# Graph block in four layers on one core: distance factors by one masked float32 product, layer-1 ReLU rounded in one pass, GRU difference on VectorE, another order of the steps

**Profiler page.** One profiled execution on the slowest core, in us unless ns is written; L12 is line 12 of the kernel. 1 busy time (PEld: TensorE's weight loads), 2 busy tenths in 40 slices (PEclk: granted clock), 3 DMA queues, 4 the chain that ended last, 5 costly groups with the idle time before them and its releaser, 6 DMA issues.

```text
span 1529.2 us, 19456 instructions
## 1 busy us (share of the span) xinstructions
PE 1327.8 (87%) x6882; PEld 1062.6 (69%) x6882; DVE 1029.2 (67%) x2290; ACT 836.4 (55%) x1361; POOL 303.9 (20%) x377
## 2 busy tenths in 40 slices
PE   4686988989889997989889898999979898899846
PEld 3565667876778676876678767886768757786536
DVE  4554568766687667766786766876788666865365
ACT  3423348654576546654486545764476554865246
POOL 1200223012221223112230123212240132201011
PEclk9897999999999999999999999999999999999957
DMA  9303523246125342156132461253331471321201
GB/s 300 57 1 124 144 50 69 77 142 176 27 71 158 99 116 56 56 166 166 27 80 78 146 165 28 70 179 96 97 70 54 153 188 19 70 83 47 65 31 60
DMA packets 54736, 147.54 MB, mean 96 GB/s; under 512 B 4720, under 2 KB 21232, under 8 KB 54512
## 3 DMA queue, kind: packets, MB, share of 16 engines
q1 hardware_dynamic: 45424, 112.75, 22.3%
q0 software_dynamic: 9216, 33.56, 12.2%
HBM read 142.09 MB, written 4.19 MB: 96 GB/s over the span
## 4 chain that ended last, share of the span: by engine, by line
PE 68%; DVE 14%; ACT 7%; issue 5%; POOL 3%; DMA 3%; SPq 0%; DVEq 0%; ACTq 0%; POOLq 0%
PE acc_q L1201 7%; PE acc_p L1029 7%; PE acc_p L1027 7%; PE acc_p L1028 7%; PE acc_q L1287 5%; PE tr_q L1027 5%; PE tr_q L1028 5%; PE tr_q L1029 5%; PE tr_q L1036 4%; PE tr_q L1194 2%; PE acc_p L1107 2%; DMA conv<-in_adj_t 2%; DVE stat L795 2%; PE acc_q L1027 2%; DVE ub L850 2%
## 5 line engine op out<-in xcount | busy, mean ns | idle before, releaser
L1027 PE MATMUL acc_p<-adj_hi,y_lo 128*128 128x512 f32 x512 | 207.2, 405 | 20.6 <-DVE adj_lo L823 20.6
L1029 PE MATMUL acc_p<-adj_hi,y_hi 128*128 128x512 f32 x512 | 202.2, 395 | 0.0
L1028 PE MATMUL acc_p<-adj_lo,y_hi 128*128 128x512 f32 x512 | 201.7, 394 | 0.0
L1287 PE MATMUL acc_q<-h,pt 128*128 128x128 f32 x1024 | 139.7, 284 | 6.9 <-ACT pt L717 6.9
L661 ACT ACTIVATE a_f<-tr_q 128x512 f32<-128x512 f32 x128 | 76.1, 594 | 115.8 <-PE tr_q L1194 115.8
L1287 PEld LDWEIGHTS acc_q<-h,pt 128*128 128x128 f32 x1024 | 130.0, 199 | 9.7 <-ACT pt L717 8.4
L927 DVE TENSOR_TENSOR a_f<-a_f,row_in 128x512 f32<-128x512 f32 x128 | 95.5, 756 | 59.9 <-ACT a_f L661 59.2
L1201 PE MATMUL acc_q<-a_f,msg 128*128 128x512 f32 x256 | 129.3, 591 | 0.0
L1027 PEld LDWEIGHTS acc_p<-adj_hi,y_lo 128*128 128x128 f32 x512 | 97.5, 191 | 39.4 <-issue 20.6
L1029 PEld LDWEIGHTS acc_p<-adj_hi,y_hi 128*128 128x128 f32 x512 | 97.2, 190 | 21.3
L1028 PEld LDWEIGHTS acc_p<-adj_lo,y_hi 128*128 128x128 f32 x512 | 97.5, 191 | 19.2
(11 more groups left out here) (249 smaller groups left out, 3157.6 us busy)
## 6 DMA issues: line engine op xcount, KB each, us to landing
adj_in<-in_adj_t SPq DMA_DIRECT2D x64, 512.0 KB, 6.7
conv<-in_adj_t POOLq DMA_DIRECT2D x64, 512.0 KB, 5.6
row_in<-in_adj_t SPq DMA_DIRECT2D x64, 512.0 KB, 3.9
row_in<-in_adj SPq DMA_DIRECT2D x64, 512.0 KB, 3.7
xb<-in_x SPq DMA_DIRECT2D x8, 512.0 KB, 8.9
out<-xb SPq DMA_DIRECT2D x16, 256.0 KB, 2.7
stage_w<-in_wpack SPq DMA_DIRECT2D x1, 1856.0 KB, 16.8
stage_c<-in_cpack SPq DMA_DIRECT2D x1, 832.0 KB, 7.2
```

The lines of the kernel that those rows point to most:

```text
L1027: pe.matmul(dst, l_lo, r_hi, start=first, stop=False)
L1028: pe.matmul(dst, l_hi, r_lo, start=False, stop=False)
L1029: return pe.matmul(dst, l_hi, r_hi, start=False, stop=last)
L1287: last = pe.matmul(acc_q[:, 0, ks(i % HB)], pt[:, n % 2, ks(j)], h3[:, ks(k)], start=k == 0, stop=k == NB - 1)
```

**Old kernel.**

- time, median of 3 runs: 1530.06 us (1523.31 to 1531.38)
- the profiled execution: its own time / its span: 1531.05 us / 1529.2 us
- mean granted TensorE clock: 0.959
- busy: PE: 1327.8 us (87%)
- busy: DVE: 1029.2 us (67%)
- busy: ACT: 836.4 us (55%)
- busy: POOL: 303.9 us (20%)
- chain that ended last: PE 68%, DVE 14%, ACT 7%, issue 5%, POOL 3%, DMA 3%

**Task.**

```python
h = maximum(layernorm(x), 0); x = x + layer0(h, adj)   # adj @ h, MLP with RMS norm and SiLU
h = maximum(layernorm(x), 0); x = x + layer1(h, adj)   # 3 hops with the row-normalised adj
h = maximum(layernorm(x), 0); x = x + layer2(h)        # below
h = maximum(layernorm(x), 0); x = x + layer3(h, adj)   # edge attention, softmax, product

def layer2(x):                                         # mask: adj
    xc = x.transpose
    x_conv = relu(bn2(conv17(relu(bn1(conv1(xc))))) + xc)
    s = x @ w_se.T + b_se                              # 3 numbers per node
    sq = sum(s * s)
    A = exp(-(sq_n + sq_m - 2 * s_n . s_m)) * mask     # 1024 x 1024
    x_nmp = A @ relu(x @ w_msg.T + b_msg)
    gi, gh = concat(x_conv, x_nmp) @ w_ih.T + b_ih, x @ w_hh.T + b_hh
    r, z = sigmoid(gi_r + gh_r), sigmoid(gi_z + gh_z)
    n = tanh(gi_n + r * gh_n)
    return (1 - z) * n + z * x
```

**Change tried.**

- `q_s`: the product with the pattern that turns the squares into the extra rows of the two factors is now one float32 product per half, made straight from the square, into the bank of that half; before it was two patterns, each on a hi and a lo part of the square. The rounding copy of the square (ACT) and its remainder (DVE) fall away. Two DVE instructions with a mask column per factor finish the factors; the factor 2 moves to the scale of the `Exp` in `q_ker`. `q_conv1` waits for other things accordingly.
- Layer 1's norm: ACT writes the ReLU straight into the rounded `y_hi`; DVE makes `y_lo` with a max. The ReLU with the weight of hop 0 (`p_acc`, h = 0) goes from ACT to DVE.
- GRU: POOL's `ht32` and its difference fall away; DVE makes the difference in two instructions, from `ht_hi` and then `ht_lo`.
- All numbers in `WHEN` and `LATER` are other ones: every engine's order of steps changes. The pattern is kept in `const`, not copied.

```diff
-    q += [("q_ht32",), ("q_nmp", 0, 0), ("q_nmp", 1, 0), ("q_nmp", 0, 1), ("q_nmp", 1, 1)]
+    q += [("q_nmp", 0, 0), ("q_nmp", 1, 0), ("q_nmp", 0, 1), ("q_nmp", 1, 1)]
...
 WHEN = [
-    7, 0, 0, 0, 0, 1, 8, 28, 71, 5, 21, 30, 56, 56, 136, 183, 212, 18, 18, 144, 150, 169, 169, 203, 169, 200,
+    114, 58, 71, 93, 93, 95, 159, 185, 309, 117, 158, 175, 180, 180, 217, 311, 379, 97, 100, 114, 122, 160, 184,
...
 # gpsimd
-            def q_ht32(b):
-                pool.wait_ge(*ker_done.at(b, 2 * NB))
-                pool.wait_ge(*ht_lo_ok.at(b, 2))
-                pool.tensor_tensor(ht32[:, :], ht_hi[:, :], ht_lo[:, :], ALU.add).then_inc(ht32_ok.sem, 1)
-            def q_gru(b, f, t):
...
-                pool.tensor_tensor(gates[f][:, 0, :], ht32[:, fs(f)], gates[f][:, 2, :], ALU.subtract).then_inc(gate_d.sem, 1)
...
 # scalar, ln and p_acc
-                    act.activation(hrow[:, fs(f)], hrow[:, fs(f)], ACT.Relu).then_inc(h1_ok.sem, 1)
-                    act.wait_ge(*h1_ok.at(b, f + 1))
-                    act.activation(y_hi[:, fs(f)], hrow[:, fs(f)], ACT.Copy).then_inc(y_hi_ok.sem, 1)
+                    act.activation(y_hi[:, fs(f)], hrow[:, fs(f)], ACT.Relu).then_inc(y_hi_ok.sem, 1)
-                    act.activation(hrow[:, fs(f)], hrow[:, fs(f)], ACT.Identity, scale=c_("hop", 0)).then_inc(w0_ok.sem, 1)
 # scalar, q_s and q_ker
-                    act.wait_ge(*ss_ok.at(b, f + 1))
-                    act.activation(ss_hi[:, fs(f)], tmp1[:, fs(f)], ACT.Copy).then_inc(ss_hi_ok.sem, 1)
-                    act.activation(a_f[s % SLOTS // 2][:, s % 2, :], tr_q[:, 0, :], ACT.Exp).then_inc(a_f_ok.sem, 1)
+                    act.activation(a_f[s % SLOTS // 2][:, s % 2, :], tr_q[:, 0, :], ACT.Exp, scale=2.0).then_inc(a_f_ok.sem, 1)
 # vector, ln, p_hop and p_acc
-                    dve.tensor_tensor(y_lo[:, fs(f)], hrow[:, fs(f)], y_hi[:, fs(f)], ALU.subtract).then_inc(y_lo_ok.sem, 1)
+                    dve.scalar_tensor_tensor(y_lo[:, fs(f)], hrow[:, fs(f)], 0.0, y_hi[:, fs(f)],
+                                             ALU.max, ALU.subtract).then_inc(y_lo_ok.sem, 1)
+                    if h == 1:
+                        dve.wait_ge(*deg_ch.at(b, 3))
+                    dve.tensor_scalar(hrow[:, fs(f)], hrow[:, fs(f)], 0.0, c_("hop", 0), ALU.max, ALU.mult).then_inc(w0_ok.sem, 1)
 # vector, q_s
-                    dve.tensor_tensor(ss_lo[:, fs(f)], tmp1[:, fs(f)], ss_hi[:, fs(f)], ALU.subtract).then_inc(ss_lo_ok.sem, 1)
...
-                    dve.tensor_tensor(tmp1[:, fs(f)], t1[:, fs(f)], early[0], ALU.add).then_inc(r32_ok.sem, 1)
-                    dve.scalar_tensor_tensor(tmp2[:, fs(f)], t1[:, fs(f)], 2.0, early[1], ALU.mult, ALU.add).then_inc(l32_ok.sem, 1)
+                    dve.scalar_tensor_tensor(tmp1[:, fs(f)], early[f], c_("mask", 0), t1[:, fs(f)], ALU.mult, ALU.add).then_inc(r32_ok.sem, 1)
+                    dve.scalar_tensor_tensor(tmp2[:, fs(f)], early[f], c_("mask", 1), t1[:, fs(f)], ALU.mult, ALU.add).then_inc(l32_ok.sem, 1)
 # vector, q_gru
+                    dve.wait_ge(*gate_n.at(b, f + 1))
+                    dve.tensor_tensor(g[:, 0, :], ht_hi[:, fs(f)], g[:, 2, :], ALU.subtract).then_inc(gate_d_hi.sem, 1)
+                    dve.wait_ge(*gate_d_hi.at(b, f + 1))
+                    dve.tensor_tensor(g[:, 0, :], g[:, 0, :], ht_lo[:, fs(f)], ALU.add).then_inc(gate_d.sem, 1)
 # tensor, q_s and q_conv1
-                    pe.wait_ge(*ss_lo_ok.at(b, f + 1))
...
-                    for dst, n in zip(early, (1, 0)):
-                        pe.matmul(dst, pat[:, n, :], ss_lo[:, fs(f)], start=True, stop=False)
-                        last = pe.matmul(dst, pat[:, n, :], ss_hi[:, fs(f)], start=False, stop=True)
-                    last.then_inc(rl_done.sem, 1)
+                    pe.wait_ge(*s_ok.at(b, f + 1))
+                    pe.wait_ge(*ss_ok.at(b, f + 1))
+                    pe.matmul(early[f], pat, tmp1[:, fs(f)], start=True, stop=True).then_inc(rl_done.sem, 1)
...
-                pe.wait_ge(*(s_ok.at(b, 1) if f == 0 else r32_ok.at(b, 2)))
-                    if f == 1:
+                    if f == 0:
+                        pe.wait_ge(*l32_ok.at(b, 1))
+                    else:
+                        pe.wait_ge(*c1_f_ok.at(b, 1))
```

More of the change, by code:

```diff
@@ L36 @@
 NV = HC + 1
[L39 to L43, removed]
+COLS = dict(bn1=(0, 4), bn2=(4, 4), bih=(8, 3), bhh=(11, 3), hop=(14, HOPS + 1), hop_b=(18, 1), eps=(19, 1), bse=(20, 1), mask=(21, 2))
+NCOL = 23
+C_KEPT = 2
+C_ROW, C_BMSG, C_B2, C_B1, C_RMS = 0, 1, 2, 3, 3 + HC
+N_CPACK = C_KEPT + 3 + 2 * HC
 class Signal:
@@ L83, in order @@
     q = [("q_ln", 2, f, t) for t in range(2) for f in range(2)] + [("q_ht", 0, f, t) for f in range(2) for t in range(2)]
[L84 to L87, removed]
+    q += [("q_s", 0, 0), ("q_s", 1, 0), ("q_s", 0, 1), ("q_s", 1, 1), ("q_s", 0, 2), ("q_s", 0, 3), ("q_s", 1, 2), ("q_s", 1, 3),
+          ("q_conv1", 0, 0), ("q_s", 0, 4), ("q_conv1", 0, 1), ("q_conv1", 1, 0), ("q_s", 1, 4), ("q_conv1", 1, 1),
+          ("q_msg", 0, 0), ("q_s", 0, 5), ("q_msg", 0, 1), ("q_s", 1, 5), ("q_msg", 1, 0), ("q_msg", 1, 1)]
     q += [("q_split", 0, 1), ("q_split", 1, 0), ("q_split", 0, 2), ("q_split", 2, 0), ("q_split", 1, 1), ("q_split", 1, 2),
@@ L128 @@
 WHEN = [
[17 rows of a table removed]
-LATER = dict(
-    tensor={53: 26, 58: 19, 64: 39, 70: 37, 76: 21, 82: 24, 86: 15, 89: 5, 94: 95, 108: 21, 111: 38, 120: 29,
[3 rows of a table removed]
[L152 to L155, removed]
[4 rows of a table removed]
-    gpsimd={23: 328},
-    sync={351: 149})
[17 rows of a table added]
+LATER = dict(
+    tensor={53: 57, 58: 59, 64: 51, 70: 50, 76: 39, 82: 20, 86: 15, 89: 14, 94: 11, 108: 29, 111: 27, 120: 27,
[4 rows of a table added]
+    vector={23: 14, 24: 14, 25: 3, 27: 3, 29: 9, 31: 9, 33: 9, 36: 11, 38: 11, 41: 11, 42: 14, 46: 26, 50: 36,
+        55: 35, 61: 48, 67: 33, 73: 36, 80: 32, 85: 18, 93: 7, 99: 6, 100: 4, 249: 77, 250: 60, 254: 41, 256:
+        38, 321: 13},
+    scalar={21: 15, 22: 2, 45: 61, 48: 64, 52: 66, 57: 52, 63: 33, 69: 41, 94: 11, 109: 8, 112: 6, 121: 21, 124:
+        2, 143: 12, 144: 10, 150: 2, 152: 2, 184: 13, 186: 16, 188: 30, 191: 38, 193: 38, 196: 57, 198: 50, 201:
+        48, 203: 37, 206: 37, 208: 28, 211: 44, 213: 45, 216: 45, 218: 65, 221: 62},
+    gpsimd={17: 42, 18: 46, 75: 11, 81: 25, 94: 68, 95: 29, 96: 33, 145: 35, 146: 49, 266: 7, 273: 38, 283: 43,
+        294: 44, 305: 40, 316: 9, 327: 4, 336: 28},
+    sync={348: 215})
 assert len(WHEN) == len(CHAIN)
@@ L194, in build @@
         w_32 = tile("w_32", [P, NV, P], F32)
-        const = tile("const", [P, P], F32)
+        const = tile("const", [P, C_KEPT, P], F32)
         eps_id = tile("eps_id", [P, P], F32)
@@ L199, in build @@
         ident_r = tile("ident_r", [P, P], F32R)
-        pat = tile("pat", [P, 2, P], F32R)
         row1 = tile("row1", [P, P], F32R)
@@ L256, in build @@
         a_f = [tile("a_f0", [P, 2, HALF], F32, at)]
-        ht32 = tile("ht32", [P, N], F32, at)
         prow[0] = tile("prow0", [P, N], F32, at)
@@ L284, in build @@
         stage_v = tile("stage_v", [P, 3, P], F32, at_q + 4 * 512)
-        stage_c = tile("stage_c", [P, N_CPACK - 1, P], F32, at_q + 7 * 512)
-        stage_sum = tile("stage_sum", [P, ODD, P], F32, at_q + (7 + N_CPACK - 1) * 512)
+        stage_c = tile("stage_c", [P, N_CPACK - C_KEPT, P], F32, at_q + 7 * 512)
+        stage_sum = tile("stage_sum", [P, ODD, P], F32, at_q + (7 + N_CPACK - C_KEPT) * 512)
         stat = [tile(f"stat{s}", [P, NB, 6], F32) for s in range(3)]
@@ L305, in build @@
         assert left >= 0, left
-        ident = const[:, :]
+        ident, pat = const[:, 0, :], const[:, 1, :]
         def psum(name):
@@ L349, in build @@
                    rstd=sig(f"ln{i}_rstd", 2), scaled=sig(f"ln{i}_scaled", 2)) for i in range(4)]
-        h0_ok = sig("h0_ok", 2); h1_ok = sig("h1_ok", 2)
+        h0_ok = sig("h0_ok", 2)
         adj_hi_ok = sig("adj_hi_ok", NB); adj_lo_ok = sig("adj_lo_ok", NB); deg_added = sig("deg_added", 16 * NB)
@@ L364, in build @@
         ht_turned = sig("ht_turned", 4); ht_hi_ok = sig("ht_hi_ok", 4); ht_lo_ok = sig("ht_lo_ok", 4)
-        s_done = sig("s_done", 2); s_ok = sig("s_ok", 2); ss_ok = sig("ss_ok", 2); ss_hi_ok = sig("ss_hi_ok", 2); ss_lo_ok = sig("ss_lo_ok", 2)
+        s_done = sig("s_done", 2); s_ok = sig("s_ok", 2); ss_ok = sig("ss_ok", 2);
         rl_done = sig("rl_done", 2); r32_ok = sig("r32_ok", 2); l32_ok = sig("l32_ok", 2); r_hi_ok = sig("r_hi_ok", 2); l_hi_ok = sig("l_hi_ok", 2)
@@ L368, in build @@
         dist_done = sig("dist_done", 2 * NB); a_f_ok = sig("a_f_ok", 2 * NB); a_m_ok = sig("a_m_ok", 2 * NB); ker_done = sig("ker_done", 2 * NB)
-        nmp_hi_ok = sig("nmp_hi_ok", 2); nmp_lo_ok = sig("nmp_lo_ok", 2); ht32_ok = sig("ht32_ok")
+        nmp_hi_ok = sig("nmp_hi_ok", 2); nmp_lo_ok = sig("nmp_lo_ok", 2)
         c1_done = sig("c1_done", 2); c1_f_ok = sig("c1_f_ok", 2)
@@ L374, in build @@
```

(81 more changed lines are left out.)

**Outcome.** Run time went down by 2.4%.

| | before | after |
|---|---|---|
| time, median | 1526.87 us (1523.31 to 1531.38, 4 runs) | 1490.22 us (1488.64 to 1490.89, 4 runs) |
| ratio, 95% interval | | 0.9764 (0.9734 to 0.9795) |
| span of the profiled execution | 1529.2 us | 1487.9 us |
| busy PE / DVE / ACT / POOL, us | 1327.8 / 1029.2 / 836.4 / 303.9 | 1316.3 / 1035.3 / 806.4 / 261.9 |
| PE's span less its busy time | 201.4 us | 171.6 us |

The change makes the kernel 2.4% faster, 36.7 us by the medians. In the traces, of 41.3 us of span, 29.8 us are idle time of PE and 11.5 us its busy time (in 6850 records against 6882).

A forecast was written before the change was run, and what follows sets the result against it. TensorE, busy 87% of the span, was taken to bound the kernel, with gains in the waits between its products. Terms: 19 (GRU start) + 11 (q_s) + 5 (layer 1) - 8 (added DVE work) = 27 us, so 1503 us, range 1476 to 1530.

The forecast's parts named there:

- 16 us for the GRU, layer 1 and the added VectorE work: GRU start gain of 19 us plus layer 1's 5 us, less 8 us for DVE passes taken over.
- The pattern products: In q_s, TensorE's waits of 14.4 us before the pattern products and 6.2 us before conv1 shrink; 11 of 20 us counted.
- The new order of all steps: DVE standing still for the GRU's tanh holds up adj_lo: 5 us more per sample, 1543 us; chance of slower overall 0.15.
- The GRU start: Without POOL's ht32 beside xc_lo, TensorE's 13.3 us wait goes, plus 6 us of lost clock: 19 us.
- 8 us of added DVE work: DVE's passes taken over in GRU and layer 1, less one in q_s, are 22 us of work; 8 us show.
- Layer 1: The single ReLU pass saves about 0.6 us per sample before its product: 5 us.
- The clock: Products behind the xc_lo wait ran 3.5 us at clock 0.57, losing about 1.5 us per sample; half counted, 6 us.

**Why the prediction was right in its direction and its range, but not in its parts.**

The forecast was 1503 us, 27 us less; measured were 1490.22 us, 36.7 us less. The main cause is one that it did not sum: the new distance factors and the new order of the steps around them, together. With the factors alone in the old order the kernel took 1532.0 us against 1527.8 (ratio 1.0017). With all else of the change, the new order too, but the old factors, it took 1522.7 us against 1529.5 (0.9952). With both it took 1490.2 us (0.9764). The other two edits, each alone in the old order, gave 0.9953 (GRU) and 0.9948 (layer 1), 0.990 if they multiply; so the new order with the old factors added nothing to them, and some 21 of the 36.7 us came only with factors and order together. In these runs each of the two is worth nothing without the other.

That the sum came near is in part luck. Its 16 us for the GRU, layer 1 and the added VectorE work measured some 15 us; its 11 us for the distance factors stand for a gain that the edit alone did not bring, and the 21 us that came in their place hang on an order that it counted only as a danger.

- *The pattern products: 11 of 20 us of waiting should go because a copy, a pass and a shared bank go.* This is the step that failed. It priced the edit as if the order were given. In the old order the edit removes 20.0 us of waiting, for the remainder of the square (ss_lo) and for the factors, and puts 15.8 us of other waits in their place: 6.9 us for conv1's ReLU, 5.9 us for the factors, 3.0 us for the last remainder; TensorE's idle time in all goes from 201.4 to 199.8 us, and the time stays. In the new order TensorE does layer-3 transpositions and products of the sample before between the short steps, and the first convolution taps before the second half of msg, and hardly waits at all. With all edits in and the new order only in this stretch, from the end of layer 3 of one sample to the GRU of the next, the kernel took 1492.6 us; with the new order everywhere else and the old one there, 1530.3 us, against 1529.3 us of the kernel before.
- *The new order of all steps as the strongest way to the slow side, at 1543 us, by a stalled adj_lo.* adj_lo (the lo part of the adjacency) made one new wait of 0.9 us: 21.7 us against 20.6, nearly all of it one wait at the start. The order was the thing that paid. The fear had a true core: without the stretch around the distance factors the new order gives all the edits' gain back (1530.3 us against 1518.0 us of the edits in the old order). In the traces 14.3 of the 17.2 us between these two are slower products (mean clock 0.952 against 0.962) rather than a stall.
- *The GRU start: 13 us of waiting for xc_lo and 6 us of lost clock, less 8 us of added DVE work for the whole change, 11 us net.* The mechanism was right: with POOL's addition gone all xc_lo passes (the lo part of the GRU's convolution input) take 0.68 us and the wait is 0. The reading of the pair as two passes of 1.9 us was not: before, the first took 3.25 us and the second 0.68 us, so that the one waits for POOL and the other does not. The size was off: alone the edit gave 0.47% (0.27 to 0.68), some 7 us. DVE's two passes made the transposition at the end of the GRU wait 14.9 us in place of 6.2; this term alone measured 8.7 us, the whole of what was set aside. In the whole change that wait is 7.8 us: the new order hides most of it. The clock fell behind the GRU start in five of eight samples before and in one with the GRU edit alone, as the prediction had it; but it fell elsewhere instead, the mean clock over the run is 0.959 in both traces, and PE's busy time went down by 2.2 us, not by the 6 us counted for the clock.
- *Layer 1: 5 us.* Measured alone: 0.52% (0.26 to 0.78), some 8 us. Right in size within its interval. The pass that went from ACT was to let the hop's product start earlier; the wait that fell, from 6.9 to 3.2 us, is that of layer 3's product for pt, its transposed operand, which ACT makes behind this pass. These 3.7 us are about half of the 8; the rest is not explained.
- *The clock* was counted only behind the xc_lo wait. It also fell behind the stretch of the distance factors in the old order, in five of eight samples of one trace and four of another, and never behind it in the new order. What this cost depends on the rest: with the new order elsewhere PE's same 6850 records took 1336.8 us with the old stretch and 1316.3 us with the new one, 20.5 us beside 23.1 us of waiting; with the old order elsewhere 1322.5 and 1314.4 us, 8.1 us beside 14.8 us.

Not tried: an order made for the old factors (shown is only that this new order needs the new ones), the new order without the GRU and layer-1 edits, and the orders of TensorE, DVE and ACT in the stretch one by one. With conv1 back ahead of the first pattern product the time was 1495.5 us (0.9773 against 0.9764), so that it isn't the place of conv1; whether the spread layer-3 blocks or the convolution taps ahead of msg give more is open.

**What to carry to other kernels.**

Price an edit that shortens a chain between engines together with the order of the work around it: a shorter chain in an unchanged static order may only rename its waits, and a new order may need the shorter chain to have anything to fill. When a diff also reorders everything, look for the stretches with several short waits in a row and ask whether the bottleneck engine now has other work there. A split like this is settled with two kernels that exchange the order of one stretch only.

**What the hardware showed that was not expected.**

Waits of TensorE of 0.7 to 0.9 us each, none longer, can be followed by half the clock: in the kernel with the new order everywhere but in the stretch of the distance factors, after 11 us in which it was busy for 8.13 us the granted clock was 0.50 for 3.3 us and 0.53 for the next 3.7 us. That is the lower of its two levels, 1.2 in place of 2.4 GHz. The Trainium skill, "TensorE: Matmul & The Clock Gate", section "Part 1: The HAM clock gate", names these two as the idle and the busy state; the stretches at 0.50 and 1.00 agree with the levels. Such waits do not always bring the fall: in the same trace it came in five of eight samples, and two of the others, busy for 8.09 of 11 us too, went on at 1.00; with the old factors put back into the changed kernel TensorE, with waits of up to 1.45 us in the sample shown, was busy for 7.86 of 11 us around its first pattern product and went on at 1.00 in six of eight samples. What decides between them no run here shows.

A float32 product of 128x512 in two records took about as long as the four fp32r products that it replaced (in the changed kernel the next instruction starts 0.86 and 1.04 us behind it; in the kernel before it starts 1.01 us behind the first of the four), so that the one product won nothing on TensorE itself; it won its own bank and a shorter way through ACT and DVE.
